# Expert results scattered to their tokens, and experts' weights loaded beneath the last graph layer

### Which function is being tuned?

```python
def _L0_ffn_ref(x, gate_w, gate_b, w1, b1, w2, b2, gamma, beta):   # x: layer norm of the rows, H=256, F=512, E=16, K=2
    gate_logits = x @ gate_w + gate_b
    topk_vals, topk_idx = jax.lax.top_k(gate_logits, K)
    topk_w = jax.nn.softmax(topk_vals, axis=-1)
    h = jax.nn.relu(jnp.einsum('bsh,ehf->bsef', x, w1) + b1)
    expert_out = jnp.einsum('bsef,efh->bseh', h, w2) + b2
    sel = jnp.take_along_axis(expert_out, topk_idx[:, :, :, None], axis=2)
    moe = jnp.sum(topk_w[..., None] * sel, axis=2)
    y = x + moe
    mu = jnp.mean(y, axis=-1, keepdims=True)
    var = jnp.var(y, axis=-1, keepdims=True)
    return (y - mu) / jnp.sqrt(var + EPS) * gamma + beta
...
x = x + _L0_ffn_ref(_layernorm(x, axis=-1)[None], ...)[0]
```

### What does the change do?

Each row sent to its expert now carries two more numbers: twice its token number, and the rank number of its first choice. The expert stage loads them with the row, compares the second with the tile's own mark, and so has the row's place among token pairs; unused rows are filled with a place behind the last token. VectorE adds the row itself to a freshly loaded copy of b2, and adds that sum to the product. GpSimd sends each result tile by indirect DMA to `token_out`, one send after another, and adds beta to `h` meanwhile. The last stage loads pairs of rows with plain loads on SyncE, weighs them, and no longer adds the normalised row or beta. The weights' 32 loads are issued by SyncE in the last graph layer, after the last use of `h_hi`, `h_lo` and the count buffers, into whose space they go (the last of them after the last use of `wl` and `wr`); TensorE waits for all of them before the first expert tile. Row buffers of the expert stage go from 2 to 4, result buffers from 1 to 4. The packing of result places on VectorE at the start of the expert stage goes.

```diff
+ROW = D + 2
...
         bank, h, hi, lo = mem.bank, mem.h, mem.h_hi, mem.h_lo
-        wl, wr = sb("wl", [P, HALVES, D], F32), sb("wr", [P, HALVES, D], F32)
...
+                    sp.wait_ge(batch_done, BATCHES * (CHUNKS + 1))
+                    for e in range(E):
+                        sp.dma_start(mem.w1[:, e, :, :], f["w1"][e].rearrange("(a p) f -> p a f", p=P)).then_inc(mem.weights_in, 16)
+                        if e == E - 1:
+                            sp.wait_ge(z_ps, 4 * CHUNKS + 1 + CREDIT)
+                        sp.dma_start(mem.w2[:, e, :, :], f["w2"][e].rearrange("(a p) f -> p a f", p=P)).then_inc(mem.weights_in, 16)
 
...
-                        last.then_inc(tables_ps, 1)
+                            nc.tensor.matmul(flips[0:1, k * P:(k + 1) * P], tile_cols[:, k:k + 1], mem.ident, start=True, stop=True)
+                        nc.tensor.matmul(flips[:, 3 * P:4 * P], xnT[:, 0:P], mem.ident, start=True, stop=True).then_inc(tables_ps, 1)
 
...
                         step(nc.vector.tensor_tensor(s, l, wide(top), ALU.is_equal))
                         step(nc.vector.tensor_tensor(s, s, each(score_rank[:]), ALU.mult))
                         step(nc.vector.reduce_max(which, s, X_AXIS))
+                        if k == 0:
+                            for first_slot, at, m in [(4 * parity(n), 0, 4)] + [(0, 4, 1)] * (tiles == 5):
+                                to = xn[:, first_slot:first_slot + m, :]
+                                step(nc.vector.tensor_copy(to[:, :, D], mem.tokens[:, bass.ds(t + at, m)]))
+                                step(nc.vector.tensor_copy(to[:, :, D + 1], best[:, 2, at:at + m]))
                         step(nc.vector.tensor_tensor(s, s, wide(which), ALU.is_equal))
                         if tiles == 5:
...
                     step(nc.vector.tensor_reduce(spot_f[:, 0:2 * tiles], at.rearrange("p e m -> p m e"), X_AXIS, ALU.add))
-                    nc.vector.tensor_copy(mem.slots[:, bass.ds(t, tiles), :].bitcast(F32).rearrange("p t k -> p (t k)"), spot_f[:, 0:2 * tiles])
                     nc.vector.tensor_copy(where[:, parity(n), 0:2 * tiles], spot_f[:, 0:2 * tiles]).then_inc(spots_ready, 1)
...
+                    step(nc.vector.tensor_scalar(mem.marks[:], flips[:, 3 * P:3 * P + XT], -1.0, float(E), ALU.mult, ALU.add))
...
                 def load(u):
 
-                    weights = sp.value_load(mem.tile_need[0:1, bass.ds(u.value(), 1)], min_val=1, max_val=E)
+                    rows_of = sp.value_load(mem.tile_need[0:1, bass.ds(u.value(), 1)], min_val=1, max_val=E)
                     at = sp.value_load(mem.tile_row[0:1, bass.ds(u.value(), 1)], min_val=0, max_val=E * REGION // P - 1)
-                    after(sp, flipped, u + -1)
-                    sp.wait_ge(w_ready, weights)
-                    sp.dma_start(xs[:, u.slot(2), :], load_v[at]).then_inc(x_in[u.slot(2)], 16)
-
-                sp.dma_start(mem.b1_rows[:], f["b1"].rearrange("e (a p) -> (e a) p", p=P)).then_inc(b1_in, 16)
-                sp.dma_start(mem.b2_all[:].rearrange("p e d -> p (e d)"), f["b2"].rearrange("e d -> (e d)").partition_broadcast(P)).then_inc(b2_in, 16)
-                for j in range(2):
-                    load(Count(None, j))
+                    after(sp, flipped, u + -3)
+                    after(sp, base_ready, u + -3)
+                    sp.wait_ge(rows_ready, rows_of)
+                    sp.dma_start(xs[:, u.slot(4), :], load_v[at]).then_inc(x_in[u.slot(4)], 16)
+
+                def load_b2(u):
+                    e = expert_of(sp, u)
+                    after(sp, y_ready, u + -3)
+                    sp.dma_start(base[:, u.slot(4), :], f["b2"][bass.ds(e, 1), :].rearrange("o d -> (o d)").partition_broadcast(P)).then_inc(base_in[u.slot(4)], 16)
+
+                sp.dma_start(b1_rows[:], f["b1"].rearrange("e (a p) -> (e a) p", p=P)).then_inc(b1_in, 16)
+                sp.dma_start(beta[:], f["beta"].partition_broadcast(P)).then_inc(beta_in, 16)
+                load(Count(None, 0))
+                load_b2(Count(None, 0))
+                load(Count(None, 1))
...
                 def step(t):
                     if (t + 4).exists(XT) and (t + 2).exists(XT):
                         load(t + 4)
-                    if (t + -1).exists(XT):
-                        after(sp, y_ready, t)
-                        sp.dma_start(store_v[(t + -1).value()], y[:]).then_inc(y_out, 16)
-
-                four_steps(sp, -2, XT, PEEL + 2, step)
-                sp.wait_ge(y_out, 16 * XT)
+                    if (t + 3).exists(XT) and (t + 2).exists(XT):
+                        load_b2(t + 3)
+
+                run(sp, step)
 
...
             def _(pool):
+                nc.gpsimd.memset(no_row[:], 0.0).then_inc(no_row_set, 1)
+                pool.wait_ge(no_row_set, 1)
+                nc.gpsimd.memset(no_row[:, D:D + 1], float(2 * N)).then_inc(no_row_set, 1)
+                pool.wait_ge(no_row_set, 2)
+
                 def fill(e):
 
                     pool.indirect_dma_start(out=mem.slot_rows, out_offset=bass.IndirectOffsetOnAxis(ap=mem.beyond[:, e:e + 1], axis=0),
...
-                def weights(e):
-                    pool.dma_start(mem.w1[:, e, :, :], f["w1"][e].rearrange("(a p) f -> p a f", p=P)).then_inc(w_in[e % 4], 16)
-                    pool.dma_start(mem.w2[:, e, :, :], f["w2"][e].rearrange("(a p) f -> p a f", p=P)).then_inc(w_in[e % 4], 16)
+                                            in_=no_row[:], in_offset=None).then_inc(filled[e % 4], 16)
+
+                for e in range(4):
                     fill(e)
-
-                for e in range(3):
-                    weights(e)
                 for e in range(E):
...
-                    pool.wait_ge(w_in[e % 4], 32 * (e // 4 + 1))
                     pool.wait_ge(filled[e % 4], 16 * (e // 4 + 1))
-                    pool.sem_inc(w_ready, 1)
-                    if e + 3 < E:
-                        weights(e + 3)
+                    pool.sem_inc(rows_ready, 1)
+                    if e + 4 < E:
+                        fill(e + 4)
+                pool.wait_ge(beta_in, 16)
+
+                def send(u):
+
+                    after(pool, y_ready, u + 1)
+                    after(pool, y_out[(u + -1).slot(4)], u + 3, times=16, over=4)
+                    pool.sem_inc(turn, 1)
+                    pool.indirect_dma_start(out=mem.token_out, out_offset=bass.IndirectOffsetOnAxis(ap=to[:, u.slot(4):u.slot(4) + 1], axis=0),
+                                            in_=y[:, u.slot(4), :], in_offset=None).then_inc(y_out[u.slot(4)], 16)
+
+                def send_and_add(u):
+                    t = bass.ds(u.value(), 1)
+                    nc.gpsimd.tensor_tensor(h[:, t, :].rearrange("p o d -> p (o d)"), h[:, t, :].rearrange("p o d -> p (o d)"), beta[:], ALU.add)
+                    send(u)
+
+                four_steps(pool, 0, TILES - 1, 4, send_and_add)
+                four_steps(pool, TILES, XT - 1, 4, send)
+                for k in range(4):
+                    pool.wait_ge(y_out[k], 16 * len(range(k, XT, 4)))
 
...
             def _(pe):
                 pe.wait_ge(b1_in, 16)
-                nc.tensor.transpose(bank[7][:, 0:E * FT], mem.b1_rows[:], mem.ident[0:E * FT, 0:E * FT]).then_inc(b1_flipped, 1)
-                w1 = mem.w1[:].rearrange("p e a f -> p e (a f)")
-                w2 = mem.w2[:].rearrange("p e a f -> p e (a f)")
+                nc.tensor.transpose(bank[7][:, 0:E * FT], b1_rows[:], mem.ident[0:E * FT, 0:E * FT]).then_inc(b1_flipped, 1)
+                pe.wait_ge(mem.weights_in, 16 * 2 * E)
...
-                    after(pe, x_in[u.slot(2)], u + 2, times=16, over=2)
+                    after(pe, x_in[u.slot(4)], u + 4, times=16, over=4)
 
                     after(pe, xT_ready, u)
                     for a in range(HALVES):
-                        last = nc.tensor.transpose(bank[0][:, a * P:(a + 1) * P], xs[:, u.slot(2), a * P:(a + 1) * P], mem.ident)
+                        last = nc.tensor.transpose(bank[0][:, a * P:(a + 1) * P], xs[:, u.slot(4), a * P:(a + 1) * P], mem.ident)
                     last.then_inc(flipped, 1)
...
-                        chain.wait(chain.n)
-                    chain.wait(chain.issue(nc.vector.tensor_scalar(late, where.bitcast(F32), float((e + 1) * REGION), None, ALU.is_ge)))
-                    if e == 0:
-                        chain.issue(nc.vector.tensor_scalar(skipped, late, mem.skip[:, 0:1], None, ALU.mult))
-                    else:
-                        chain.issue(nc.vector.scalar_tensor_tensor(out=skipped, in0=late, scalar=mem.skip[:, e:e + 1], in1=skipped, op0=ALU.mult, op1=ALU.add))
-                chain.wait(chain.n)
-                chain.wait(chain.issue(nc.vector.scalar_tensor_tensor(out=where, in0=skipped, scalar=-float(P), in1=where.bitcast(F32), op0=ALU.mult, op1=ALU.add)))
                 dve.wait_ge(b1_ready, 1)
-                dve.wait_ge(b2_in, 16)
 
...
                 def result_out(u):
```

(116 more changed lines are left out.)

63 lines of the change are left out of this document (28 added, 35 removed).

### Where does the old version spend its time?

The page is one execution under the profiler, slowest core; times in us unless marked ns, Lnnn a source line. Parts: engine busy times, 40 slices in busy tenths (PEclk is TensorE's granted clock), DMA queues, the critical chain, the costliest instruction groups (busy, mean ns, idle before and its releaser), DMA issues. The chain is left out here.

```text
span 4281.2 us, 66848 instructions
## 1 busy us (share of the span) xinstructions
PE 3428.7 (80%) x14977; PEld 2540.0 (59%) x14978; DVE 2478.6 (58%) x6346; ACT 1077.1 (25%) x2364; POOL 454.6 (11%) x477
## 2 busy tenths in 40 slices
PE   1879537776666599999999999999999973999900
PEld 0546324443333278888878888878888862666600
DVE  7997789999987677777731111133333332444466
ACT  0431103579999600000000000000000000222222
POOL 1530010000000000000000000001111114000077
PEclk6986559999999899999999999999999986999955
DMA  3000001245555477777677777777777746111132
GB/s 90 1 1 30 31 20 81 120 190 228 242 242 242 167 257 242 242 242 242 211 247 247 248 247 245 231 242 256 257 260 262 259 142 229 64 64 64 62 96 90
DMA packets 210453, 741.78 MB, mean 173 GB/s; under 512 B 27014, under 2 KB 95265, under 8 KB 208675
## 3 DMA queue, kind: packets, MB, share of 16 engines
q1 hardware_dynamic: 157816, 531.01, 37.6%
q10 hardware_dynamic: 36396, 163.77, 9.4%
q0 software_dynamic: 16128, 45.68, 3.1%
HBM read 539.62 MB, written 200.74 MB: 173 GB/s over the span
## 5 line engine op out<-in xcount | busy, mean ns | idle before, releaser
L1123 PE MATMUL psum<-counts_slot,h_hi 128*128 128x512 f32 x3456 | 1114.1, 404 | 33.8 <-DMA counts_slot<-counts 33.8
L1123 PE MATMUL psum<-counts_slot,h_lo 128*128 128x512 f32 x3456 | 1071.9, 391 | 0.0
L941 PE MATMUL psum<-hot_col,hot_lane 128*128 128x512 bf16 x2208 | 582.9, 401 | 251.2 <-DVE hot_col L916 163.7
L1123 PEld LDWEIGHTS psum<-counts_slot,h_lo 128*128 128x128 f32 x3456 | 651.6, 189 | 140.6
L1123 PEld LDWEIGHTS psum<-counts_slot,h_hi 128*128 128x128 f32 x3456 | 638.0, 189 | 156.9 <-issue 35.8
L941 PEld LDWEIGHTS psum<-hot_col,hot_lane 128*128 128x128 bf16 x2208 | 308.1, 145 | 526.3 <-issue 454.8
L916 DVE TENSOR_SCALAR hot_col<-iota_h,step_cols 128x512 bf16<-128x512 f16 x2208 | 601.6, 341 | 0.0
L1396 DVE TENSOR_TENSOR z<-psum,bn_rows 128x256 f32<-128x256 f32 x147 | 62.4, 424 | 839.1 <-PE psum L1151 837.6
L1381 DVE TENSOR_TENSOR bn_rows<-bn_rows,counts_slot 128x512 f32<-128x512 f32 (+1 forms) x612 | 404.0, 660 | 50.6 <-DVE bn_rows L1381 36.4
L966 ACT COPY bucket_tiles<-psum 128x512 f32<-128x512 f32 (+1 forms) x637 | 360.4, 566 | 194.1 <-POOLq L952 173.3
L969 ACT COPY psum<-zeros 128x512 f32<-128x512 f32 x636 | 382.8, 602 | 0.1
(11 more groups left out here) (319 smaller groups left out, 3666.4 us busy)
## 6 DMA issues: line engine op xcount, KB each, us to landing
counts_slot<-counts SPq DMA_DIRECT2D x576, 768.0 KB, 4.1
counts<-bucket_tiles ACTq DMA_DIRECT2D x180, 768.0 KB, 3.3
w<-in_L_ffn_w POOLq DMA_DIRECT2D x32, 512.0 KB, 8.5
slot_x<-slot_rows SPq DMA_DIRECT2D x113, 128.0 KB, 2.1
slot_out<-slot_y SPq DMA_DIRECT2D x113, 128.0 KB, 1.7
counts<-bucket_tiles ACTq DMA_DIRECT2D x12, 1024.0 KB, 3.9
counts_slot_last<-counts SPq DMA_DIRECT2D x36, 256.0 KB, 2.7
counts_slot<-counts_last SPq DMA_DIRECT2D x45, 192.0 KB, 2.4
```

The lines of the kernel that those rows point to most:

```text
L941: nc.tensor.matmul(mem.psum[:, bass.ds(bank, CHUNK)], hot_lane[:, j, :, i], hot_col[:, j, i, :], start=False, stop=False, skip_group_check ...
L1123: last = nc.tensor.matmul(sums_of[parity(n)][a][:, :], form(rows[:, s, a * P:(a + 1) * P]), form(cells), start=start, stop=stop)
```

### How long did it take before?

| | before |
|---|---|
| time, median of 3 | 4277.27 us (4275.34 to 4277.5) |
| the profiled execution | 4282.93 us |
| span of its profile | 4281.2 us |
| granted TensorE clock, mean | 0.913 |
| last products of the graph layers / first expert product | about 3517 us / 3593 us |
| first instruction of the last stage | about 4078 us |
| busy: TensorE, VectorE, ScalarE, GpSimd | 80%, 58%, 25%, 11% |

### What was expected?

Bounds: the wait before the first expert product, TensorE in the expert stage's middle, GpSimd in the last stage (VectorE after the change). Sum: 4277 - 50 - 23 + 9 = 4213 us, between 4192 and 4245, chance of faster 0.93.

### What happened to the run time?

The edit saved 1.7% of the run time.

| | before | after |
|---|---|---|
| time, median of 4 | 4277.39 us (4275.34 to 4281.57) | 4206.09 us (4201.27 to 4209.95) |
| ratio after to before | | 0.9828, 95% interval 0.9816 to 0.9840 |
| span of the profile | 4281.2 us | 4208.2 us |

The account below looks back on a forecast made before the run.

Parts of the forecast that it names:

- the main term: Last stage: without the gathers VectorE sets the pace at about 2.75 us a tile, saving some 50 us over 49 tiles.
- the sum of VectorE's chain: Last stage: durations 0.48, about 0.4 waiting for the power, 0.66, 0.41, 0.41, 0.18, 0.15, given as about 2.75 us a tile.
- The start of the expert stage: Expert stage's start: near 3580 instead of 3593 us, plus ten us lost by the first nine tiles; 23 us saved.
- the price of 6: End of last graph layer: 6 us lost to weights' traffic beside its last row sends and a few small VectorE steps.
- The ramp: First nine tiles of the expert stage: the ten us they lose to weight and store traffic go away.
- The scattered sends: End of the expert stage: the last sends land one after another, costing 3 us.
- The middle of the expert stage: Expert stage's middle: stays at 4.1 us a tile; added VectorE work and GpSimd's indirect send fit into idle time.
- the rival of the prediction: Expert stage's middle: 113 sends wait for one another, 5 us each, GpSimd the limit, near 4315 us; chance of slower 0.05.

### Why was the prediction right, and where two of its terms were not?

The prediction was 4213 us (4192 to 4245), faster; the measured time is 4206.09 us. The sign and the range were right, and so was the mechanism of the main term, that VectorE's chain would set the pace once the gathers were gone. That the sum came within 7 us was partly luck, since two mis-sized terms mostly cancelled: the last stage gave 22.6 us more than was said, and the boundary between the expert stage and the last stage took 13 us more.

The main cause: the last stage went from 198.3 to 125.7 us between its first sum and the end, because a tile there takes 2.45 us instead of 3.78 (49 x 1.33 = 65 us). Before, GpSimd was the limit: two gathers of 1.02 us, a power (the variance to the power -1/2) of 0.60, an addition of 0.74 and the gaps between them. Now the limit is a loop: VectorE's step from the shift (the first operation that uses the power) to the variance, and GpSimd's power behind it. With the two gathers put back into the changed kernel it took 4266.93 us, 61 more, though VectorE's step stayed short. With VectorE's two dropped operations put back instead, it took 4249.17 us, 43 more. So both were needed: plain loads alone would have uncovered a step of VectorE of 3.31 us.

**The last stage was forecast to go to 2.75 us a tile and to save 50 us; it saved 72.6.** The step that failed is the sum of VectorE's chain, which added durations (0.48 + 0.4 + 0.66 + 0.41 + 0.41 + 0.18 + 0.15, and a margin). In the trace one operation's record reaches into the next one's, so the distance from start to start is what counts: 0.59 from shift to statistics, 0.34 to the product with gamma, 0.32 to the aggregate, 0.21 to the variance, 0.99 through the power to the next shift, together 2.45. These distances could nearly all be read in the timeline before the change: 0.60 us there from the shift to the next operation, though the shift is recorded with 0.68, and 1.01 from variance to shift in the last tiles, where the gathers are over. That makes 0.3 us a tile, 15 us. A further 4 us lie at the kernel's end: behind the last addition there were 8.9 us before and are 4.8 now. There GpSimd's drain, the instruction that empties its queue when its block ends, lasted 8.1 us beyond that addition after 98 gathers; now it lasts 0.1 us, and the last store's landing is what remains. The last 4 us lie at the stage's start: from the first sum to the first power there were 5.6 us, since GpSimd issued the gathers of four tiles first (4078.7 to 4088.5 us), and are 1.4 now. The timeline of the kernel before:

```profile
4151.63 0.68 DVE L1869 SCALAR_TENSOR_TENSOR acc_shift<-acc_mv 128x1 f32<-128x1 f32 x1 [0.89 <-POOL acc_mv L869]
4152.23 0.41 DVE L1872 TENSOR_TENSOR acc_norm<-acc_norm,ffn_gamma 128x256 f32<-128x256 f32 x1
...
4264.28 0.15 DVE L1883 TENSOR_SCALAR acc_mv<-acc_mv 128x1 f32<-128x1 f32 x1
...
4265.29 0.67 DVE L1869 SCALAR_TENSOR_TENSOR acc_shift<-acc_mv 128x1 f32<-128x1 f32 x1 [0.44 <-POOL acc_mv L869]
```

**The start of the expert stage was forecast to give 23 us less 6; it gave 16.3 up to the last expert product.** Right in mechanism and in size. The first product was put near 3580 us, before the price of 6, and started at 3588.3, 4.8 us earlier than before. Of those 8 us, 5.8 are the price: VectorE waits 3.26 us for the mixed rows of the last tile, the added operations of the routing take 0.7 us, and the last rows sent land 1.7 us later. The other 2.5 us were not taken apart. The ramp, the first ten tiles, gave the other 11.5 us, forecast as 10. Before, the stores of the single result buffer landed in 6.2 us there, beside the weights' loads, and in 1.7 us in the middle, and the tiles stood up to 6.9 us apart for 4.1. With the early weights alone on the kernel before, single result buffer and all, the stores landed in 1.7 us (median), the last product ended as early as in the changed kernel, and the time fell by 12.9 us (interval of the ratio 0.9953 to 0.9978, so 9 to 20 us).

The wait of VectorE for the mixed rows, in the timeline of the kernel after:

```profile
3531.87 0.42 DVE L1432 TENSOR_TENSOR h<-h,bn_rows 128x256 f32<-128x256 f32 x1 [3.26 <-DMA bn_rows<-x_mix]
```

**The scattered sends were forecast to cost 3 us at the end of the stage; the gap between last product and first sum grew by 15.9, from 9.7 to 25.6 us.** The step that failed took the sends' landing for all that follows them. The last three results come within 5 us, their sends stand 5.3 and 3.3 us apart, and the last has landed 7.4 us after the last result, where the last store before took 1.8 us: 5.6 us more. The larger part is GpSimd's drain of 9.30 us when its block ends, which all engines wait for at the barrier; before, GpSimd had ended its block 438 us earlier. From the barrier to the first sum there are 2.1 us more (8.3 for 6.1), and what is awaited last there is gamma, loaded behind six loads of 256 KB. The last product and its result came 1.2 us closer together, which makes the 15.9. With plain stores instead of sends the gap was 11.3 us and the time 4190.18 us; with the sends kept and one drain placed at tile 90, it was 17.2 us and 4197.81 us.

**The middle of the expert stage was forecast to stay at 4.1 us a tile; it did.** TensorE is busy in 200.00 of 200.00 us. A send landed after 2.6 us (median), forecast as 2.8, and where sends had to wait for one another they stood 5.3 and 3.3 us apart at the end of the stage, and 3.2 us in the run with a drain in the middle. GpSimd waited 299.8 us for results over the stage, so up to the last tiles the chain of issue and landing was never the limit, and the rival of the prediction (5 us a send, 4315 us) did not come about. The waits of the stage after (engine, line, what it waited for, us in total, times, longest):

```profile
POOL token_out L1664 <- DVE slot_y L1790: 299.8, 108, 3.3
...
POOL token_out L1664 <- DMA token_out<-slot_y,slot_to: 9.6, 3, 4.3
```

### What carries over to other kernels?

When the busiest engine of a loop is relieved, work out the loop that takes over from start-to-start distances in the timeline, not from durations, and ask whether it is shorter only because of another part of the same change: here each part undone alone cost 43 to 61 of the 73 us. When indirect DMAs move to another stage, look at where GpSimd's block ends: as long as it ends early its drain is free, and at the end of the stage all engines wait for it. A drain placed where the engine has slack took 8 of the 9 us back. The same drain stands at the end of the last graph layer, 8.07 us before and after the change, between the landing of the last rows sent and the first instruction of the expert stage, and no run moved it.

### What did the runs show of the hardware?

- GpSimd's drain at the end of a block takes about 0.083 us for each DMA that it has issued since its last drain: 1.36 us after 16, 1.45 after 17, 3.98 after 48, 8.07 after 98. Drains whose record begins before the instruction in front of them fit when they are counted from that instruction's end: 8.74 us after 106 in the kernel with a drain in the middle, and 8.08 after 98 at the end of the kernel before. After 129 it took 9.30, less than in proportion; whether that is a ceiling stays open, and so does what is done in that time. One drain far ahead of the change does not fit: in the sort it ends 3.1 to 3.2 us after the last of 18 indirect DMAs, for the 1.5 that 0.083 us each would give (its record, 18.6 to 20.0 us long, begins behind the sixth of them). That was not looked into. The Trainium skill, page "VectorE: DVE Perf Modes", section "The DRAIN you can't avoid", knows a drain of about 12 ns, constant, in the preamble and postamble on all engines. GpSimd's drains here, 1.36 to 9.30 us, are another thing, and the measurement decides.
- The shift of the last stage, an operation of VectorE on 128x1 with two inputs in SBUF, takes 0.16 us in the first tiles and 0.67 once GpSimd's addition of 0.72 us starts just ahead of it; it ends with that addition. Both forms in the kernel after are these:

```profile
4084.73 0.16 DVE L1903 SCALAR_TENSOR_TENSOR acc_shift<-acc_mv 128x1 f32<-128x1 f32 x1 [0.46 <-POOL acc_mv L871]
```

```profile
4151.41 0.72 POOL L1869 TENSOR_TENSOR res<-acc_norm,h 128x256 f32<-128x256 f32 x1
4151.48 0.67 DVE L1903 SCALAR_TENSOR_TENSOR acc_shift<-acc_mv 128x1 f32<-128x1 f32 x1 [0.44 <-POOL acc_mv L871]
```

The Trainium skill, page "SBUF — State Buffer", section "Who interferes with whom", says that a VectorE instruction with two inputs in SBUF contends with a GpSimd instruction that reads SBUF, and calls their shared ports an exclusive lock. The trace agrees, with 0.67 beside 0.16 us. The wait lies in the loop that sets the pace: the shifts of the kernel after stand 1.93 us apart before that addition begins and 2.45 from then on. An order without it might give 46 x 0.52, some 24 us, an estimate from these spacings; none was tried.
